# Gated cross-attention and routed FFN: the last tile's probabilities multiplied by the reciprocals on VectorE instead of GpSimd

**Profiler page.** The page is one execution under the profiler, slowest core; times in us unless marked ns, Lnnn a source line. Parts: engine busy times, 40 slices in busy tenths (PEclk is TensorE's granted clock), DMA queues, the critical chain, the costliest instruction groups (busy, mean ns, idle before and its releaser), DMA issues.

```text
span 347.0 us, 9327 instructions
## 1 busy us (share of the span) xinstructions
PE 320.5 (92%) x2915; PEld 257.2 (74%) x2915; DVE 259.5 (75%) x725; ACT 217.2 (63%) x851; POOL 155.7 (45%) x139
## 2 busy tenths in 40 slices
PE   3999999899999999999999759999999999999990
PEld 3898766677778888887887548777778888878850
DVE  2699753788989999988986628899995755757451
ACT  1368478998888999999951127868644444444420
POOL 8153021333544544444443202457874746556452
PEclk9999999899999999999999969999999999999997
DMA  5960150224232341514153454666434343433200
GB/s 180 362 234 1 31 213 0 81 77 135 65 121 71 113 127 58 160 40 153 31 184 126 136 132 145 191 223 186 152 108 159 128 161 115 153 115 127 83 12 0
DMA packets 26675, 42.40 MB, mean 122 GB/s; under 512 B 2985, under 2 KB 20997, under 8 KB 26501
## 3 DMA queue, kind: packets, MB, share of 16 engines
q1 hardware_dynamic: 20805, 34.69, 29.8%
q0 software_dynamic: 1872, 4.23, 3.5%
q10 hardware_dynamic: 3952, 2.89, 2.9%
HBM read 29.56 MB, written 6.34 MB: 103 GB/s over the span
## 4 chain that ended last, share of the span: by engine, by line
PE 69%; ACT 9%; DVE 9%; DMA 3%; issue 3%; ACTq 2%; POOL 2%; SPq 1%; DVEq 0%; POOLq 0%
PE ps L968 19%; PE ps L983 17%; PE ps L834 11%; PE ps L865 10%; ACT WALL L680 6%; PE ps L825 4%; DMA WALL<-in_x_dram 3%; PE ps L804 2%; PE ps L816 2%; DVE bst L1057 2%; ACT WALL L403 2%; PE ps L935 1%; ACTq L710 1%; ACT pth L664 1%; DVE WALL L1031 1%
## 5 line engine op out<-in xcount | busy, mean ns | idle before, releaser
L680 ACT ACTIVATE WALL<-ps,nb 128x77 f32<-128x77 f32 x256 | 78.9, 361 | 13.7 <-DVE nb L1169 13.7
L968 PE MATMUL ps<-fxh,WALL 128*128 128x128 f16 x528 | 82.2, 224 | 3.1 <-DVE fxl L1303 3.0
L734 ACT ACTIVATE hid<-ps,b1c 128x128 f32<-128x128 f32 x184 | 52.2, 372 | 48.4 <-PE ps L968 48.4
L600 POOL TENSOR_TENSOR hl<-hid,hh 128x1024 f16<-128x1024 f32 x22 | 46.7, 2124 | 60.7 <-DVE hh L1324 60.7
L983 PE MATMUL ps<-WALL,hh 128*128 x184 | 69.1, 380 | 0.8 <-DVE yo L1294 0.8
L583 POOL TENSOR_TENSOR WALL<-WALL,rz 128x1232 f32<-128x1232 f32 x16 | 36.0, 2248 | 68.2 <-DVE rz L1200 68.2
L680 ACT ACTIVATION_READ_ACCUMULATOR WALL<-ps,nb 128x1 f32 x256 | 62.1, 243 | 0.0
L968 PEld LDWEIGHTS ps<-fxh,WALL 128*128 x528 | 49.7, 100 | 12.6 <-issue 5.7
L983 PE MATMUL ps<-WALL,hl 128*128 x184 | 49.9, 273 | 0.0
L865 PE MATMUL ps<-WALL,xth 128*128 128x462 f16 (+1 forms) x192 | 48.5, 336 | 0.4 <-ACT WALL L680 0.4
L834 PE MATMUL ps<-vwh,pth 128*128 128x256 f16 x160 | 44.1, 276 | 0.0
(11 more groups left out here) (147 smaller groups left out, 677.7 us busy)
## 6 DMA issues: line engine op xcount, KB each, us to landing
stage<-in_L_ffn_w_dram SPq DMA_DIRECT2D x16, 1024.0 KB, 5.5
w1c<-WALL SPq DMA_DIRECT2D x13, 512.0 KB, 3.0
rr<-rowbuf SPq DMA_DIRECT2D x23, 130.0 KB, 2.1
WALL<-in_x_dram SPq DMA_DIRECT2D x4, 512.0 KB, 10.8
xr<-in_x_dram ACTq DMA_DIRECT2D x16, 128.0 KB, 2.1
WALL<-in_L_xattn_Wq_dram SPq DMA_DIRECT2D x1, 1024.0 KB, 9.7
WALL<-in_L_xattn_Wv_dram SPq DMA_DIRECT2D x1, 1024.0 KB, 10.8
WALL<-in_L_xattn_Wo_dram SPq DMA_DIRECT2D x1, 1024.0 KB, 12.4
```

The lines of the kernel that those rows point to most:

```text
L600: pool.tensor_tensor(hl[:, par, :, :], hid[:, par, :, :], hh[:, par, :, :], ALU.subtract).then_inc(f_hl, 1)
L680: ins = act.activation(probs[:, par, h * KEYS:(h + 1) * KEYS], S[g][:, (h - h0) * KEYS:(h - h0 + 1) * KEYS], ACT.Exp, bias=nb[:, h:h + 1], ...
L734: ins = act.activation(hid[:, par, cc, :], ps[2 + 2 * par + g][:, c * P:(c + 1) * P], ACT.Gelu, bias=b1c[:, bass.ds(e * FC + cc, 1)], scal ...
L968: ins = pe.matmul(dst, w, r[:, par, k, :], start=(k == 0 and i == 0), stop=(k == DK - 1 and i == 2))
```

**Old kernel.**

- time, median of 3: 348.74 us (348.51 to 349.19)
- profiled execution: time / span: 348.69 us / 347.0 us
- mean granted TensorE clock: 0.979 of full speed
- busy: PE / DVE / ACT / POOL: 320.5 / 259.5 / 217.2 / 155.7 us
- chain that ended last, by engine: PE 69%, ACT 9%, DVE 9%, DMA 3%, POOL 2%
- POOL multiply, 16 of them (L583): 36.0 us, 2248 ns each

**Task.**

```python
Q, K, V = LN(x) @ Wq, ctx @ Wk, ctx @ Wv          # 16 heads of 64
probs = softmax(Q @ K.T / 8) * indicators          # 1024 x 77 for each head
x = x + tanh(g_xattn) * ((probs @ V) @ Wo)
h = LN(x)
expert = argmax(h @ wr + br)                       # 8 experts
x = x + tanh(g_ffn) * (gelu(h @ w1[expert] + b1[expert]) @ w2[expert] + b2[expert])
```

**Modification.** In step 15 POOL no longer multiplies. VectorE does it right behind the reciprocals of that tile, heads 0 to 7 first, then heads 8 to 15 (128 x 616 each), and ahead of its placing of tile 11 and of `low_probs` of tile 14. TensorE may transpose the first four chunks of 128 columns after the first half and the other six after the second. The other 15 tiles and the counts of `keep_warm` stay as they are.

```diff
@@ gpsimd, body(s, quad)
                 if has(s, 3):
                     deviation(s - 3)
-                if has(s, 0):
+                if s < T - 1:
                     pool.wait_ge(s_rz, s + 1)
                     pv = probs[:, par, 0:HK].rearrange("p (h k) -> p h k", h=H)
                     pool.tensor_tensor(pv, pv, rz[:, par, :].unsqueeze(2).to_broadcast([P, H, KEYS]),
@@ tensor
             def turned_probs(t):
                 pe.wait_ge(s_nm, t + 1)
                 for g, (c0, n) in enumerate(PTB):
+                    if g == 1 and t == T - 1:
+                        pe.wait_ge(s_nm, T + 1)
                     wait(pe, s_pl, NB * (t - 1) + g + 1)
@@ vector, body(s, quad)
                 dve.wait_ge(s_ex, NB * (s + 1))
                 dve.reciprocal(rz[:, par, :], z[:, par, :]).then_inc(s_rz, 1)
+                if s == T - 1:
+                    dve.wait_ge(s_rz, T)
+                    for j in range(2):
+                        hs = slice(j * PAIRS, (j + 1) * PAIRS)
+                        pv = probs[:, par, 0:HK].rearrange("p (h k) -> p h k", h=H)[:, hs, :]
+                        dve.tensor_tensor(pv, pv, rz[:, par, hs].unsqueeze(2).to_broadcast([P, PAIRS, KEYS]),
+                                          ALU.mult).then_inc(s_nm, 1)
                 low_of_vw(vw_parts(s)[-1:])
```

**Predicted.** The tail was taken as bound by TensorE to 187.2 us, then a serial chain from the last tile's row on DVE; 1.6 us added less 0.68 us idle delays it 0.9 us: 348.74 + 0.9 = 349.6 us, range 348.9 to 350.7.

**After the run.** The kernel needs nearly the same time, 0.20% more.

| | before | after |
|---|---|---|
| time, median (lowest to highest), 20 runs each | 348.74 us (348.06 to 349.55) | 349.44 us (349.00 to 349.98) |
| span of the profiled execution | 347.0 us | 348.1 us |
| mean granted TensorE clock | 0.979 | 0.985 |
| busy: PE / DVE / ACT / POOL | 320.5 / 259.5 / 217.2 / 155.7 us | 319.1 / 261.5 / 217.8 / 153.5 us |

The ratio is 1.0020 (95% interval 1.0013 to 1.0027): the kernel became 0.70 us slower, 0.45 to 0.94 us by the interval. The step is small, but clear of zero.

What follows compares the result with a forecast made beforehand.

Steps and rivals of the forecast that it cites:

- Nothing is gained by taking the multiply from POOL: Tail: removing POOL's 2.25 us frees little; seven filling matmuls hold TensorE until about POOL's end, transposes start 0.06 us after.
- The price of the multiplies, 1.6 us: DVE, last tile: 0.79 us per 616 columns; both multiplies with the wait for the reciprocals push DVE back about 1.6 us.
- The doubled rate: Case for a smaller loss: DVE's multiplies take 0.45 us each, leaving 0.2 to 0.3 us of delay, 349.0 us.
- The 0.68 us to spare: DVE up to the last tile's row: only 0.32 and 0.36 us of idle time can absorb the delay.
- TensorE moved back by 0.45 us: Product of tile 14: TensorE starts about 0.45 us later, as tile 13's row must first leave its bank.
- Nothing behind the row takes the delay back: After the last tile's row: the chain is serial, so the row's 0.9 us delay reaches the end, 349.6 us.
- More idle time may cost TensorE clock: Start of the expert phase: TensorE idling in the tail may lower its clock; a microsecond more would give 350.6 us.

**Why the prediction was right.**

The main cause: the last tile's two multiplies, 1.51 us, stand on DVE ahead of everything that DVE still has to do up to the last tile's row, and DVE has only 0.80 us to spare up to there; the row starts 0.68 us later, and the kernel takes 0.70 us more (348.74 to 349.44 us). With only one of the two multiplies, heads 8 to 15 of the last tile left undivided, the loss is gone (348.62 beside 348.71 us); with a third multiply added, and POOL still idle, it doubles (350.14 us, +1.43). The hand-over to TensorE in two halves costs nothing: the second multiply ended 1.02 us before the transposes began.

The forecast was 349.6 us (348.9 to 350.7), from 1.6 us of new work on DVE less 0.68 us to spare. Of its three chances, 0.60 went to slower and 0.30 to a time within 0.2%; the ratio of 1.0020 (1.0013 to 1.0027) lies on the border of the two and does not decide between them.

- **Nothing is gained by taking the multiply from POOL.** Right, but the reason was half of it. The claim was that the seven filling matmuls keep TensorE until POOL would end. In the changed kernel a second wait stands behind the first: the transposes write into banks that DVE must empty first, by taking out the low halves of tile 14. Without the seven matmuls TensorE idled 0.79 us and waited for those low halves, and the transposes started 2.81 us after the last tile's reciprocals with and without them (349.44 and 349.19 us, within each other's uncertainty). Taking the fillers out is therefore not enough; the banks would have to be free earlier too.
- **The price of the multiplies, 1.6 us.** A little too much. From two other instructions 0.79 us had been worked out for 616 columns; one took 796 ns. But two in a row took 1.51 us, 0.08 us less than the sum, and DVE was pushed back by 1.48 us. The Trainium skill ("VectorE: DVE Perf Modes", The perf-mode tier table) has fp32 `tensor_tensor` in SBUF in the 1x mode only, 2293 ns for 2048 elements. By that rate 616 elements would take some 690 ns, an estimate from the page's figure; the trace's 796 ns lie much nearer to it than to half of it. The doubled rate, 0.45 us for each multiply, which had been named as the strongest way to a smaller loss, did not come.
- **The 0.68 us to spare.** Too little by 0.12 us, which is the other part of the miss. It was the sum of DVE's two idle times, 0.32 and 0.36 us, each counted from the end of the instruction before it. But with no wait an instruction starts before the one ahead has ended: the last row starts 0.14 us after the start of an instruction that takes 0.23 us. What DVE could give back at the two places was 0.40 and 0.45 us; in between it lost 0.06 us. The trace before has a third idle time of DVE on the way, 0.59 us for POOL. It was rightly left out, though without a word: it is 0.59 us after the change too, since POOL waits there for DVE.
- **TensorE moved back by 0.45 us, because the row of tile 13 must be out of its bank.** It was 0.32 us, and by another way: the transposes started 0.18 us later (2.81 instead of 2.63 us after the reciprocals) and took 1.44 instead of 1.30 us; in the kernel's text they wait for the low halves bank by bank. The row of tile 13 was out at 179.50 + 0.41 = 179.91 us, 0.17 us before the product of tile 14 began (180.08). That is read from the trace; no run tests it alone. None of it sets the end: the last row waits for DVE, whose delay is 0.36 us larger than TensorE's.
- **Nothing behind the row takes the delay back.** Right as far as can be seen: 0.68 us at the row, 0.70 us in the medians, whose interval is 0.45 to 0.94 us. That the two agree to 0.02 us is in part luck.
- **More idle time may cost TensorE clock.** It did not here. The granted clock from 202 to 214 us was 0.72 in both traces, and 1.00 from 230 to 300 us. The low stretch came later after the change (0.89 instead of 0.59 from 202 to 205 us, 0.86 instead of 1.00 from 210 to 214 us), as the work did.

The sum was 1.6 - 0.68 = 0.9 us and should have been 1.48 - 0.80 = 0.68 us: both terms were off by 0.12 us, in the same direction. The mechanism, DVE's queue less its idle time, held.

The table by stretches, of the kernel before and after it of the changed one, shows the clock; its columns are the length, the busy us of PE, PEld, DVE, ACT and POOL, the granted clock, the DMA share and GB/s.

```profile
202.00:214.00 12.00, 9.21 (x103) 8.39 (x102) 5.99 (x13) 7.29 (x16) 1.48 (x1) 0.72 0.36 101
```
```profile
202.00:214.00 12.00, 8.61 (x96) 7.97 (x95) 6.00 (x12) 5.90 (x12) 0.34 (x1) 0.72 0.39 92
```

**What to carry to other kernels.**

When work moves to another engine, add its load to that engine's queue and subtract only the idle time up to the next point where the chain joins that queue; here 1.48 us met 0.80 us. Measure that idle time from start to start of the instructions, against a stretch with no wait; counted from ends it was 0.12 us too small here. An idle time whose releaser itself waits for the engine in question is no reserve. A shorter wait for one semaphore gains nothing while another, here the banks still to be emptied, ends at the same place. Compare two traces from an instruction near the change and not from the span's start: a load that landed 0.63 us later at the start had moved all that followed by 0.62 to 0.69 us.

**What the hardware showed that was not expected.**

An fp32 multiply on DVE with both operands in SBUF and one on POOL stood in each other's way. Beside one DVE multiply of 128 x 616, POOL's of 128 x 1232 took 2.67 us instead of 2.25. With two on DVE, the second, started while POOL's ran, took 2.84 us instead of 0.80 and ended 0.66 us after POOL's. The Trainium skill ("SBUF — State Buffer", Who interferes with whom) says that a DVE instruction with two SBUF inputs contends with a GpSimd instruction that reads SBUF, and calls the port pair that the two share an exclusive lock. The traces agree: in the first, POOL's started 0.16 us behind DVE's, beside which it ran for 0.58 us, and took 0.42 us longer; in the second, DVE's second multiply still needed 0.66 us after POOL's end, most of the 0.80 us that it takes alone. In the change itself it plays no part, since POOL's multiply is gone when DVE's run. But it made one, two and three extra multiplies on DVE, added while POOL kept its own, cost 0.45, 2.50 and 3.85 us where 0.0, 0.68 and 1.43 us had been expected.
